# First attention: the copy stacks and the output projection move behind the transposes in TensorE's list

**Trace summary.** One profiled execution on the slowest core, in us unless ns is written; L12 is line 12 of the kernel. 1 busy time (PEld: TensorE's weight loads), 2 busy tenths in 40 slices (PEclk: granted clock), 3 DMA queues, 4 the chain that ended last, 5 costly groups with the idle time before them and its releaser, 6 DMA issues. The chain is left out here.

```text
span 2006.1 us, 45171 instructions
## 1 busy us (share of the span) xinstructions
PE 1625.5 (81%) x12300; PEld 1223.1 (61%) x12300; DVE 1572.5 (78%) x4356; ACT 1441.7 (72%) x4477; POOL 1165.9 (58%) x1700
## 2 busy tenths in 40 slices
PE   2888888894699999997899999894986777777576
PEld 2666666663366666675566666683675565565465
DVE  4887777777699999744899999466739999999744
ACT  2997788887477777643777777546858888888645
POOL 1665555565577777542677777521038888888501
PEclk9998898997799999988899999897969989989888
DMA  5100000000000000000000000000034444444001
GB/s 163 26 2 2 1 2 2 1 1 2 1 2 0 0 0 0 1 1 0 1 1 0 0 0 0 1 1 2 8 105 129 126 126 126 125 125 126 22 12 42
DMA packets 47319, 64.54 MB, mean 32 GB/s; under 512 B 8916, under 2 KB 21184, under 8 KB 47040
## 3 DMA queue, kind: packets, MB, share of 16 engines
q1 hardware_dynamic: 47168, 62.93, 11.2%
HBM read 60.29 MB, written 2.62 MB: 31 GB/s over the span
## 5 line engine op out<-in xcount | busy, mean ns | idle before, releaser
L785 POOL TENSOR_SCALAR w_probs<-w_probs,w_sum 128x192 f32<-128x192 f32 (+1 forms) x512 | 253.1, 515 | 183.5 <-DVE w_sum L919 182.3
L467 POOL TENSOR_SCALAR a_probs<-a_probs,a_sum 128x256 f32<-128x256 f32 x512 | 243.4, 497 | 175.3 <-DVE a_sum L569 175.2
L1500 POOL TENSOR_TENSOR Y<-m_b_rows,m_du 128x1024 f32<-128x1024 f32 x128 | 300.8, 2365 | 68.8 <-PE ps L1666 36.5
L836 ACT ACTIVATE w_probs<-w_scores,w_min 128x192 f32<-128x192 f32 (+1 forms) x512 | 212.1, 417 | 105.7 <-DVE w_min L913 104.8
L508 ACT ACTIVATE a_probs<-a_scores,a_min 128x256 f32<-128x256 f32 x512 | 253.7, 501 | 23.0 <-DVE a_min L563 22.9
L1544 ACT ACTIVATE ps<-m_dt,m_A 128x255 f32 (+1 forms) x512 | 217.4, 471 | 30.3 <-DVE Y L1592 30.0
L563 DVE CUSTOM_DVE_ANT_0 a_scores<-ps,a_dist 128x256 f32<-128x256 f32 x512 | 186.4, 420 | 62.2 <-PE ps L647 36.4
L775 POOL TENSOR_TENSOR w_rs<-w_qk,w_xpos 128x256 f32<-128x256 f32 x256 | 207.4, 840 | 33.0 <-DVE w_qk L889 30.4
L965 PE MATMUL ps<-w_qkv,w_hT 128*128 128x512 f32 x384 | 196.0, 647 | 3.9 <-DVE w_hT L876 3.9
L1666 PE MATMUL ps<-Y,ident 128*128 128x256 f32 x512 | 136.4, 413 | 55.1 <-DVE Y L1598 55.1
L1592 DVE TENSOR_TENSOR_SCAN Y<-ps,Y 128x1024 f32<-128x1024 f32 x64 | 145.8, 2279 | 19.9 <-ACT ps L1544 19.7
(11 more groups left out here) (204 smaller groups left out, 4168.7 us busy)
## 6 DMA issues: line engine op xcount, KB each, us to landing
m_b_rows<-m_bc_rows SPq DMA_DIRECT2D x128, 256.0 KB, 4.3
m_c_rows<-m_bc_rows SPq DMA_DIRECT2D x64, 256.0 KB, 3.2
X<-in_x SPq DMA_DIRECT2D x4, 512.0 KB, 6.7
out_x<-X SPq DMA_DIRECT2D x8, 256.0 KB, 2.6
w_qkv<-in_wqkv SPq DMA_DIRECT2D x2, 768.0 KB, 4.5
a_copies_in<-in_copies SPq DMA_DIRECT2D x1, 1024.0 KB, 6.2
g_w<-in_w SPq DMA_DIRECT2D x2, 341.0 KB
a_rope<-in_rope SPq DMA_DIRECT2D x1, 512.0 KB, 3.9
```

Of the source, the lines that this page charges most:

```text
L467: e.tensor_scalar(pr, pr, SM[:, u, 4 * q + j:4 * q + j + 1], 1.0, ALU.mult, ALU.mult).then_inc(S["n_ready"], 1)
L785: e.tensor_scalar(pr, pr, SM[:, m, s, j:j + 1], 1.0, ALU.mult, ALU.mult).then_inc(S["n_ready"], 1)
L836: e.activation(PR[:, t, s, j, to:to + n], SBS[:, s, j, 0:n], ACT.Exp, scale=-1.0, bias=MN[:, m, s, j:j + 1], accum_out=SM[:, m, s, j:j + 1 ...
L1500: e.tensor_tensor(HB[:, k % NH, :, :, :], BB[:, k, :, :].unsqueeze(2).to_broadcast([P, PN, CH, SEQ]), DU[:, m, :, :].unsqueeze(1).to_broad ...
```

**Starting point.**

| | before |
|---|---|
| time, median of 3 runs | 1996.74 us (1989.34 to 1997.27) |
| time of the profiled execution | 2007.9 us |
| its span | 2006.1 us |
| TensorE busy (matmuls) | 1625.5 us (81%) |
| VectorE busy | 1572.5 us (78%) |
| ScalarE busy | 1441.7 us (72%) |
| GpSimd busy | 1165.9 us (58%) |
| mean granted clock of TensorE | 0.929 |

**Computes.**

```python
q, k, v = heads(x @ Wq.T), heads(x @ Wk.T), heads(x @ Wv.T)      # 16 heads, dk = 8
q, k = _rope(q, sin, cos), _rope(k, sin, cos)
scores = jnp.einsum('bhqd,bhkd->bhqk', q, k) / jnp.sqrt(jnp.float32(dk))
scores = scores + slopes[None, :, None, None] * rel[None, None]  # rel = -|i - j|
attn = jax.nn.softmax(scores, axis=-1)
out = jnp.einsum('bhqk,bhkd->bhqd', attn, v).transpose(0, 2, 1, 3).reshape(B, S, D)
return out @ Wo.T
```

**Patch.** In the step function of TensorE's list, the transposes of the quad that is three steps old (`lagged(turn, 3, ...)`) now stand ahead of the output projection (`finish`, which does work in step 5 alone) and ahead of the copy stacks (`prepare` in steps 6 and 7). The parts of `prepare` in steps 1, 2 and 3 stay ahead of the transposes. No instruction is added or removed, and no other engine's list changes.

```diff
                         def step(n, before, cur, ahead):
                             if cur is not None:
                                 scores(*cur, n)
+                            if ahead is not None and n < 6:
+                                prepare(*ahead, n)
+                            lagged(turn, 3, n, before, cur)
                             if before is not None:
                                 finish(*before, n)
-                            if ahead is not None:
+                            if ahead is not None and n >= 6:
                                 prepare(*ahead, n)
-                            lagged(turn, 3, n, before, cur)
                             lagged(weigh, 4, n, before, cur)
```

**Outcome.** Slower: a run takes 1.2% more time than it did.

The kernel became slower: 2020.72 us (median of 4 runs, 2013.22 to 2025.09) beside 1994.49 us for the kernel before (median of 4 runs, 1989.34 to 1997.27). The ratio on record is 1.0119, with a 95% interval of 1.0093 to 1.0145; the two medians alone would give 1.0132. Forecast were 2002 us, and 8 times in 10 between 1990 and 2012. A second comparison gave 1.0089 (1.0053 to 1.0126), 2022.72 us beside 2004.69.

The account below looks back on a forecast made before the run. ScalarE was taken to pace the first attention at full clock; 15 prepared sequences x 0.35 us of delay made 5 us slower, 2002 us, 8 times in 10 between 1990 and 2012.

Parts of the forecast that it names:

- What bounds: First attention at full clock: ScalarE paces it, busy 68.82 of 75 us, against 66.87 for TensorE's matmuls and 63.85 for VectorE.
- The gap before the second half of the transposes: Step 6: the stacks, about 1.0 us, fill TensorE's wait for ScalarE's bank; the transposes' second half still starts at 160.49.
- The delay by order: Step 7: scores and VectorE's moves 1.0 us later; less 0.64 slack, ScalarE some 0.35 us later per sequence, 5 us in all.
- perhaps somewhat more where the granted clock is halved: Addition to the 5 us loss over 15 prepared sequences: stacks take double at halved clock; no size given.
- The other side: Steps 6 and 7, TensorE last: closing 0.7 us waits gives about 1 us a sequence, 1982 us; faster by over 0.5%: 0.13.

**Why the prediction was wrong.**

The prediction forecast 2002 us, 5 us slower than before; the change cost 1.19% (about 24 us; the medians lie 26 us apart), and 0.89% (about 18 us) in a second comparison.

**What caused the loss.** In step 6 TensorE has two pieces of work that are independent of each other: the copy stacks (matmuls with 0/1 matrices that prepare the next sequence's q and k) and the transposes of the probabilities, whose second half needs a PSUM bank that ScalarE empties. With the transposes ahead of the stacks, TensorE does their first half and then stands 1.77 us for that bank (1.6 to 2.1 us over the sequences). In 9 of 15 sequences (7 in a second trace) the granted clock then fell to its lower level while the stacks, the product with V and the next scores ran; in one such window of 3.5 us it was 0.52. With 13 useless matmuls put into that wait the clock stayed at 1.00, and the kernel took 1.0044 (1.0020 to 1.0067) of the time before instead of 1.0119 (1.0093 to 1.0145). The same filling in a kernel that moved step 6's stacks alone brought 1.0169 down to 1.0032. And with step 6's stacks put back ahead of the transposes, or put between their halves, the time was that of before (0.9996 and 0.9995).

**What bounds: right.** The prediction held that ScalarE paces this part at full clock. In the kernels without the long wait the sequences follow each other every 25.0 to 25.2 us, as before, wherever the projection and step 7's stacks stand.

**The gap before the second half of the transposes: right.** The prediction said that the stacks lie in a wait that TensorE has anyway, so that moving them frees nothing. With the stacks between the halves TensorE waits 0.58 us more for the same bank, and the time is unchanged.

**The delay by order: right in mechanism, and nearly in size.** It gave the scores 1.0 us and ScalarE 0.35 us of delay a sequence, 5 us in all. With the wait filled the scores come 0.94 us later and the exponentials 0.30 us in the sequence that was followed, and the distance between sequences grows by about 0.3 us. The kernel lost 0.44% (0.20 to 0.67) in that form, some 9 us, and 0.32% (0.09 to 0.55), some 6 us, with step 6's stacks alone moved and the wait filled.

**The step that failed: "perhaps somewhat more where the granted clock is halved".** The prediction took the clock as it lay in the trace before and put no number on a change of it. It had seen that the transposes' second half could not start sooner, so TensorE would stand between the halves, and did not ask what 1.77 us at one place, instead of 0.72 and 0.15 us at two, do to the clock. Where the clock fell, a sequence took 1.1 to 1.5 us longer than the same sequence with the wait filled, up to five times the order's 0.3. From the first copy of the high part to the last, the sequences took 407.3 us before, 411.0 with the wait filled and 420.2 after. Five of the fifteen distances in these sums hold a jump of the loop, and those vary from 30.6 to 32.6 us even in the kernels without half clock in step 6; over the other ten, 2.9 us are the order's and 8.9 the clock's. The second comparison's 1.0089 and the 1.0032 of the kernel with step 6's stacks alone moved and the wait filled were taken on one chip; 0.57%, about 11 of 18 us, lie between them.

The trace before held one such case, which the prediction did not use. The stacks of the very first sequence have no other work of TensorE around them; TensorE waits 2.53 us for them, and the clock, 1.00 during that wait, is 0.50 behind it although TensorE is then busy throughout:

```profile
36.90 0.38 PE L635 MATMUL ps<-a_qk_high,a_copies 128*128 128x256 f32 x1 [2.53 <-DVE a_qk_low L551]
...
37.20:40.50 3.30, 3.30 (x16) 3.06 (x14) 1.23 (x2) 0.60 (x1) 0.00 (x0) 0.50 0.60 186
```

The Trainium skill, "TensorE: Matmul & The Clock Gate", section "A second HAM failure mode: psum-queue depth-cycling", tells of a related pattern: frequent short idle times between groups of matmuls, in a kernel that goes through the PSUM banks in turn, let the clock swing between its two levels. The trace agrees in that an idle time spent on a bank is enough: TensorE stands 1.77 us, and the clock goes 1.00, 0.52, 1.00. Here it is one such wait in each sequence of about 25 us.

**The other side.** The prediction's way to a faster kernel was that closing the 0.7 us waits before the stacks gives back about 1 us a sequence. Those waits did close, and a longer one opened behind the first half of the transposes.

**What stays open.** Why the same wait was followed by half clock in some sequences and not in others is not shown. It lies between two groups of transposes; a wait of this length between other matmuls was not tried. Part of the loss lies behind the first attention, where the code is the same: that part took 1529.5 to 1530.0 us in the three traces with half clock in step 6 and 1521.4 to 1526.7 us in the five without, 3 to 8 us, and what links the two was not tested. Nor is it shown why moving step 6's stacks alone is worse (1.0169) than all three moves together, though its trace shows more half clock: 14 of 15 sequences instead of 9.

**What to carry to other kernels.**

Before moving work in TensorE's list, look for the wait that the move can't shorten (here for a bank that another engine empties) and see what filled it. Here the work in that wait was free, and taking it out cost twice, once by its delay and once by the clock behind the longer idle time. Price a new TensorE wait not by its length alone but by what runs behind it at half clock. If a forecast rests on rows at full clock, the wait's effect on the clock is a term of its own; filling the wait with useless matmuls is a cheap experiment that separates it from the order.

**What the runs showed of the hardware.**

A single TensorE wait of 1.6 to 2.1 us in a sequence, with TensorE busy for most of the time around it, was enough for the clock to fall, though not each time: in 9, 7 and 14 of 15 sequences of three traces, 30 of 45, with waits of the same length in the sequences where it did not. In the five traces without such a wait in step 6 it fell there in none of 75 sequences; in the kernel before, for one, TensorE stood 0.72 and 0.15 us in step 6 and 0.53 us in step 7. The lower level then lasted 3 to 7 us; in the windows looked at, TensorE was busy through nearly all of it (3.50 of 3.50 us in the changed kernel; 6.80 of 6.80 and 5.31 of 6.80 in the one that moved step 6's stacks alone).

Adding 13 matmuls of 128x256 (1.8 us of TensorE's time) to each sequence made the kernel that moved step 6's stacks alone 1.4% faster, from 1.0169 to 1.0032 of the time before.
